# Regrouping the last two groups' gate, join and second normalisation across three engines

### Which function is being tuned?

```python
h = patches(x) @ W + b                          # 32 sequences x 92 tokens, D = 128
z = layernorm(h)
xn = z / max(norm(z) / sqrt(128), eps) * ln_g
u, v, base = split(silu(xn @ uv_w.T + uv_b))    # 256, 256, 128 wide
q, k = rope(base * gamma[i] + beta[i])
kern = square(relu((q @ k.T + w_bias[t - s]) / sqrt(128)))
h = h + (u * (kern @ v)) @ o_w.T + o_b + z
y = layernorm(h)
# one maximum of |y| over everything, one of |weight|; both go to fp8 (e4m3) and back
h = h + fp8(y * 448 / max|y|) @ fp8(weight * 448 / max|w|) * (the two scales)
```

### What does the change do?

- The last group's second gate product (u times kern @ v) is made in three pieces, one per tile, and the output products follow tile by tile. The output bias goes onto TensorE between the two halves of the kernel-times-values product, and the transposes of the sixth group's outputs go behind the output products.
- The scale and the rounding of the feed-forward weight go from step 5 and the last step to steps 1, 2 and 3.
- VectorE makes the negated mean; GpSimd multiplies it by the power for every group (`nmr2`), and makes the outputs by multiply and add instead of subtract and multiply. In the steps but the last two, the sine products come ahead of these outputs.
- The maximum of a group is taken one step later, ahead of the first gate.
- In the step ahead of the last, TensorE does the scores ahead of the swapped base product. In the last step, the statistics of the seventh group follow its join at once.

```diff
@@ -398,27 +400,28 @@
 
                 mm(ffn_ps[n][:, 0:NT * D], ident, h2[:, n * NT * D:(n + 1) * NT * D], start=True, stop=False)
 
-            def output_by_tile(g):
-
-                prods = prod[g.par], wo
-
-                def part(j, c):
-                    return mm(out_bank(j)[:, 0:D], prods[0][:, c, TILE[j]:TILE[j] + 128], prods[1][:, c, :],
-                              start=False, stop=(c == 1))
+            def output_bias(g):
 
                 pe.wait_ge(h2_ready, g.n)
                 pe.wait_ge(kern_ready, G)
                 pe.wait_ge(res_ready, G)
                 for j in range(NT):
                     mm(out_bank(j)[:, 0:D], ones2[:, :], row2[:, R_OB:R_OB + D], start=True, stop=False)
+
+            def output_by_tile(g):
+
+                prods = prod[g.par], wo
+
+                def part(j, c):
+                    return mm(out_bank(j)[:, 0:D], prods[0][:, c, TILE[j]:TILE[j] + 128], prods[1][:, c, :],
+                              start=False, stop=(c == 1))
+
                 pe.wait_ge(prod_ready, 2 * g.n + 1)
-                part(0, 0)
-                part(1, 0)
-                pe.wait_ge(prod_ready, 2 * g.n + 2)
-                part(0, 1).then_inc(o_tile_ready, 1)
-                part(1, 1).then_inc(o_tile_ready, 1)
-                part(2, 0)
-                part(2, 1).then_inc(o_tile_ready, 1)
+                for j in range(NT):
+                    part(j, 0)
+                for j in range(NT):
+                    pe.wait_ge(gate_tile, j + 1)
+                    part(j, 1).then_inc(o_tile_ready, 1)
 
             def base_product(g):
                 if g.there():
@@ -457,13 +460,15 @@
                 if k.n != 0:
                     base_product(g)
                 if g.last():
+                    scores(k)
+                if g.last():
 
 
                     pe.wait_ge(wswp_ready, 1)
                     pe.wait_ge(res_ready, g.n)
                     split_product(scores_bank(g)[:, 0:T], (wswp[:, 0, :], wswp[:, 1, :]),
                                   (xnTh[g.par][:, :], xnTl[g.par][:, :]), True, True).then_inc(swp_ready, 1)
-                if k.n != 0 and not k.last():
+                if k.n != 0 and k.n < G - 2:
                     scores(k)
                 if k.n != -1:
                     tokens(k + 3)
@@ -527,8 +532,8 @@
                             last = mm(per_batch(kv_ps[c], b), vv[g.par][:, b, c * 128:(c + 1) * 128],
                                       per_batch(kern[g.par], b), start=True, stop=True)
                         last.then_inc(kv_ready, 1)
-                if k.last():
-                    transpose_output(k + -2)
+                        if g.last() and c == 0:
+                            output_bias(g)
                 g = k + 1
                 if g.last():
 
@@ -546,6 +551,7 @@
                         pe.wait_ge(h2_ready, g.n)
                 if g.last():
                     output_by_tile(g)
+                    transpose_output(k + -2)
                 elif g.there():
                     to = so_ps[:, 0:NT * D].rearrange("p (j d) -> p j d", j=NT)
                     mm(to, ones2[:, :], row2[:, R_OB:R_OB + D].unsqueeze(1).to_broadcast([128, NT, D]),
@@ -722,7 +728,7 @@
                 g = k + -1
                 if k.last():
 
-                    act.wait_ge(offset2_ready, 1)
+                    act.wait_ge(poff_ready, g.n + 1)
                     for j in range(1, NT):
                         last = run(yn[g.par][:, j, :], h2[:, (g.n * NT + j) * D:(g.n * NT + j + 1) * D], ACT.Identity,
                                    scale=rr2[g.par][:, j:j + 1], bias=nmr2[g.par][:, j:j + 1])
@@ -732,7 +738,7 @@
 
             def step_past_last():
 
-                act.wait_ge(offset2_ready, 2)
+                act.wait_ge(poff_ready, G)
                 p = (G - 1) % 2
                 run(yn[p][:, NT - 1, :], h2[:, (G * NT - 1) * D:G * NT * D], ACT.Identity,
                     scale=rr2[p][:, NT - 1:NT], bias=nmr2[p][:, NT - 1:NT]).then_inc(yn_rest_ready, 1)
@@ -813,17 +819,19 @@
                     if g.late():
                         pool.wait_ge(yn_ready, g.n - 1)
                     nc.gpsimd.tensor_tensor(rr2[g.par][:, :], powin2[:, :], expo[:, 0:NT], ALU.pow).then_inc(pow2_ready, 1)
+                    wait(pool, pow2_ready, g.n + 1)
+                    wait(pool, nmean_ready, g.n + 1)
+                    nc.gpsimd.tensor_tensor(nmr2[g.par][:, :], nmean2[:, :], rr2[g.par][:, :], ALU.mult).then_inc(poff_ready, 1)
 
             def second_output(g):
 
                 if g.there():
-                    wait(pool, mean2, g.n + 1)
-                    wait(pool, pow2_ready, g.n + 1)
+                    wait(pool, poff_ready, g.n + 1)
                     wait(pool, amax_ready, g.n - 1)
                     wait(pool, yt_ready, g.n - 1)
                     for j in range(NT):
                         last = nc.gpsimd.tensor_scalar(yn[g.par][:, j, :], h2[:, (g.n * NT + j) * D:(g.n * NT + j + 1) * D],
-                                                       mv2[g.par][:, j, 0:1], rr2[g.par][:, j:j + 1], ALU.subtract, ALU.mult)
+                                                       rr2[g.par][:, j:j + 1], nmr2[g.par][:, j:j + 1], ALU.mult, ALU.add)
                     last.then_inc(yn_ready, 1)
 
             def first_powers(g):
@@ -843,19 +851,17 @@
                     first_powers(k + 3)
                 if (k + 1).last():
                     sines(k + 1)
-                second_powers(k + -1)
+                    second_powers(k + -1)
+                else:
+                    second_powers(k + -1)
+                    sines(k + 1)
                 if k.there() and not k.last():
                     second_output(k + -1)
-                if not (k + 1).last():
-                    sines(k + 1)
                 if k.last():
                     g = k + -1
-                    pool.wait_ge(mean2, g.n + 1)
-                    pool.wait_ge(pow2_ready, g.n + 1)
-                    pool.wait_ge(amax_ready, g.n - 1)
-                    pool.wait_ge(yt_ready, g.n - 1)
+                    pool.wait_ge(poff_ready, g.n + 1)
                     nc.gpsimd.tensor_scalar(yn[g.par][:, 0, :], h2[:, g.n * NT * D:(g.n * NT + 1) * D],
-                                            mv2[g.par][:, 0, 0:1], rr2[g.par][:, 0:1], ALU.subtract, ALU.mult).then_inc(yn_part_ready, 1)
+                                            rr2[g.par][:, 0:1], nmr2[g.par][:, 0:1], ALU.mult, ALU.add).then_inc(yn_part_ready, 1)
                 if k.n != -1:
                     first_powers(k + 3)
 
@@ -946,6 +952,14 @@
                     v.scalar_tensor_tensor(prod[g.par][:, c, :], kv_ps[c][:, 0:T], 1.0 / D, uT[g.par][:, c, :],
                                            ALU.mult, ALU.mult).then_inc(prod_ready, 1)
 
+            def gate_last_tile(j):
+
+                g = Group(0, G - 1)
+                lo, hi = (TILE[j] if j < NT - 1 else 2 * 128), min(TILE[j] + 128, T)
+                wait(dve, kv_ready, 2 * g.n + 2)
+                v.scalar_tensor_tensor(prod[g.par][:, 1, lo:hi], kv_ps[1][:, lo:hi], 1.0 / D, uT[g.par][:, 1, lo:hi],
+                                       ALU.mult, ALU.mult).then_inc(gate_tile, 1)
+
             def rotate(g, c):
                 if g.there():
 
@@ -980,29 +994,25 @@
 
             def second_means(g):
                 if g.there():
-                    wait(dve, yn_ready, g.n - 1)
-                    wait(dve, raw2, g.n + 1)
+                    wait_apart(dve, raw2, g.n + 1, con_in, 16)
                     for j in range(NT):
-                        last = v.bn_aggr(mv2[g.par][:, j, :], bn2[:, j, :])
+                        last = v.bn_aggr(mv2[:, j, :], bn2[:, j, :])
                     last.then_inc(mean2, 1)
 
             def second_variances(g):
                 if g.there():
                     wait(dve, mean2, g.n + 1)
-                    wait(dve, pow2_ready, g.n)
-                    v.tensor_scalar(powin2[:, :], mv2[g.par][:, :, 1], EPS, None, ALU.add).then_inc(powin2_ready, 1)
-
-            def second_offset(g):
-                if g.there():
-                    wait(dve, pow2_ready, g.n + 1)
-                    v.scalar_tensor_tensor(nmr2[g.par][:, :], mv2[g.par][:, :, 0], -1.0, rr2[g.par][:, :],
-                                           ALU.mult, ALU.mult).then_inc(offset2_ready, 1)
-                    if not (g + 1).there():
-
-                        for j in range(NT - 1):
-                            last = v.tensor_scalar(yn[g.par][:, j, :], h2[:, (g.n * NT + j) * D:(g.n * NT + j + 1) * D],
-                                                   mv2[g.par][:, j, 0:1], rr2[g.par][:, j:j + 1], ALU.subtract, ALU.mult)
-                        last.then_inc(yn_ready, 1)
+                    wait(dve, poff_ready, g.n)
+                    v.tensor_scalar(powin2[:, :], mv2[:, :, 1], EPS, None, ALU.add).then_inc(powin2_ready, 1)
```

(59 more changed lines are left out.)

### What does the profiler show before the change?

The page is one execution under the profiler, slowest core; times in us unless marked ns, Lnnn a source line. Parts: engine busy times, 40 slices in busy tenths (PEclk is TensorE's granted clock), DMA queues, the critical chain, the costliest instruction groups (busy, mean ns, idle before and its releaser), DMA issues. The chain is left out here.

```text
span 99.3 us, 2050 instructions
## 1 busy us (share of the span) xinstructions
PE 89.4 (90%) x660; PEld 80.4 (81%) x660; DVE 81.1 (82%) x279; ACT 63.0 (63%) x146; POOL 52.9 (53%) x62
## 2 busy tenths in 40 slices
PE   5996896999899999999999999899899999949960
PEld 1575784989799999999999999799799985528850
DVE  5698939799986986999698699489999988699940
ACT  3704798394394788399399758966836115897630
POOL 1596558127369838938974993891719255000000
PEclk9999999999999999999999999999999999999999
DMA  2950015023051005004201100300000000001595
GB/s 52 333 154 8 0 26 129 7 66 85 0 91 60 0 15 137 10 0 89 69 0 38 45 0 0 76 7 0 0 0 0 0 0 3 0 0 43 175 261 135
DMA packets 6492, 5.25 MB, mean 53 GB/s; under 512 B 849, under 2 KB 6353, under 8 KB 6482
## 3 DMA queue, kind: packets, MB, share of 16 engines
q1 hardware_dynamic: 6064, 4.93, 18.9%
q10 hardware_dynamic: 418, 0.20, 0.8%
HBM read 2.30 MB, written 1.51 MB: 38 GB/s over the span
## 5 line engine op out<-in xcount | busy, mean ns | idle before, releaser
L527 PE MATMUL bank<-kern,vv 92*128 92x92 f32 x128 | 15.6, 275 | 1.0 <-ACT kern L643 1.0
L527 PEld LDWEIGHTS bank<-kern,vv 92*128 92x128 f32 x128 | 14.9, 192 | 1.6 <-issue 1.6
L797 POOL TENSOR_TENSOR pcos<-base,con 128x368 f32<-128x368 f32 x8 | 7.8, 972 | 14.5 <-ACT base L625 14.5
L825 POOL TENSOR_SCALAR yn<-h,mv,rr 128x128 f32<-128x128 f32 x18 | 14.1, 795 | 1.0 <-POOL rr L815 1.0
L946 DVE SCALAR_TENSOR_TENSOR prod<-bank,uT 128x368 f32<-128x368 f32 x16 | 8.5, 536 | 5.2 <-PE bank L527 5.2
L625 ACT ACTIVATE uT<-bank 128x368 f32<-128x368 f32 x14 | 6.4, 475 | 9.2 <-PE bank L335 9.1
L815 POOL TENSOR_TENSOR rr<-powin,expo 128x3 f32<-128x3 f32 x8 | 7.2, 897 | 7.8 <-DVE powin L993 7.8
L556 PE MATMUL bank<-wo,prod 128*128 128x128 f32 x84 | 10.5, 275 | 0.0
L556 PEld LDWEIGHTS bank<-wo,prod 128*128 128x128 f32 x84 | 10.3, 191 | 0.0
L447 PEld LDWEIGHTS bank<-wtok,xT 128*128 128x128 f32 x48 | 7.2, 225 | 3.7 <-DMA xT<-patches 1.4
L838 POOL TENSOR_TENSOR rr<-powin,expo 128x6 f32<-128x6 f32 x7 | 9.6, 1374 | 1.0 <-DVE powin L1083 1.0
(11 more groups left out here) (152 smaller groups left out, 238.3 us busy)
## 6 DMA issues: line engine op xcount, KB each, us to landing
xT<-patches SPq DMA_DIRECT2D x8, 184.0 KB, 2.6
bswp<-base SPq DMA_DIRECT2D x14, 92.0 KB, 2.2
out<-h SPq DMA_DIRECT2D x7, 128.0 KB, 2.0
wuv<-uv_t SPq DMA_DIRECT2D x1, 320.0 KB, 3.2
out<-h SPq DMA_DIRECT2D x1, 224.0 KB, 2.7
out<-h SPq DMA_DIRECT2D x2, 112.0 KB, 2.4
con<-consts SPq DMA_DIRECT2D x1, 156.0 KB, 3.5
wo<-o_t SPq DMA_DIRECT2D x1, 128.0 KB, 3.4
```

The lines of the kernel that those rows point to most:

```text
L527: last = mm(per_batch(kv_ps[c], b), vv[g.par][:, b, c * 128:(c + 1) * 128], per_batch(kern[g.par], b), start=True, stop=True)
L825: last = nc.gpsimd.tensor_scalar(yn[g.par][:, j, :], h2[:, (g.n * NT + j) * D:(g.n * NT + j + 1) * D], mv2[g.par][:, j, 0:1], rr2[g.par][: ...
```

### How long did it take before?

| what | us |
|---|---|
| median of 3 runs (lowest, highest) | 101.99 (101.62, 102.95) |
| the profiled execution's own time | 101.45 |
| its span in the profile | 99.3 |
| TensorE busy in the span | 89.4 |
| VectorE busy in the span | 81.1 |
| ScalarE / GpSimd busy in the span | 63.0 / 52.9 |
| TensorE busy from 18 to 66 us | 47.21 of 48 |
| VectorE busy from 18 to 66 us | 40.22 of 48 |
| GpSimd busy from 18 to 66 us | 33.26 of 48 |

### Faster or slower?

| | before | after |
|---|---|---|
| median of 20 runs, us (lowest, highest) | 101.61 (101.24, 102.95) | 102.15 (101.82, 102.65) |
| the profiled execution's own time, us | 101.45 | 102.65 |
| its span, us | 99.3 | 100.5 |
| GpSimd / VectorE busy in the span, us | 52.9 / 81.1 | 49.0 / 83.1 |

What follows compares the result with a forecast made beforehand. TensorE (47.21 of 48 us busy) was to bound the loop, VectorE's order the last two groups. First tile join +0.8, VectorE's offsets -0.2, GpSimd's last offset +0.2, earlier rotations -0.2: 101.99 + 0.6 = 102.6 us, range 101.3 to 103.7.

Steps and rivals of the forecast that it cites:

- that work moved on the other engines inside the loop neither gains nor costs: Loop, 18 to 66 us: with TensorE busy 47.21 of 48 us, moved quantisation and GpSimd's multiplication gain or cost little.
- GpSimd's outputs end 0.55 us later: Sixth group's outputs: the offsets' multiplication (about 0.4 us) plus start gap delays them, and the seventh join, some 0.55 us.
- the bias on TensorE halts the last product until the seventh join and so delays the gates: Last kernel-times-values product: the output bias between its halves waits for the seventh join; first tile joins near 81.5, not 80.68.
- the forecast's 1.3: Last kernel-times-values product: halted by the bias, it finishes near 80.4 us instead of 79.08.
- The forecast's own list of that work: VectorE between seventh and first tile's join: statistics, first gate, means, variances, negated mean, three partial gates; about 3 us.
- The forecast's 0.2 for the offsets that leave VectorE there: Tail: VectorE no longer makes the offsets, -0.2 us.
- taking the rounding out of the last step only lets VectorE arrive earlier at the same wait for GpSimd: Last groups: the quantisation ended just ahead of VectorE's 0.24 us wait for GpSimd's outputs; removing it only brings earlier arrival.
- The named way to the other side: Last groups: seventh join starts near 77.3, tile gates overlap products, first tile joins 0.7 us sooner; time 101.3 us.

### Why was the prediction right in direction and wrong in its reason?

The forecast was 102.6 us, 0.6 slower than the 101.99 known then, with the loop at nothing and the loss in the last two groups. Measured were 102.15 against 101.61 us, a ratio of 1.0046. The time lies in the forecast range by luck: the loop, put at nothing, lost 0.8 to 1.1 us in the traces, and the last groups, put at 0.6 slower, gained 0.34.

**The main cause is VectorE's new order in the loop: the weight's rounding in steps 1 to 3, and the maximum of a group taken a step later, ahead of the first gate.** With these two put back and all else of the change kept, the kernel takes 101.58 us, 0.9993 of the kernel before (0.9969 to 1.0017), against 1.0046 (1.0032 to 1.0060) with the whole change; the two intervals do not meet. The products of kernel and values of groups 0 and 6, 50.66 us apart before and 51.76 changed, are then 50.76 apart.

How the two share it is less sharp. The rounding put back alone gave 101.98 us and 1.0021 (0.9994 to 1.0048). With TensorE's scores put back too it was 1.0025 (1.0003 to 1.0047); with the maximum put back as well, 0.9993 with the changed order of the scores and 0.9985 (0.9956 to 1.0013) with the old one. About half each is the reading, and single intervals overlap. In the changed kernel the maximum's old place was not tried with the rounding left in the loop.

**The failed step: that work moved on the other engines inside the loop neither gains nor costs.** It was argued from TensorE's 47.21 busy us of 48. That share told what bound the loop, not how far the next chain lay behind it. The row to read was VectorE's idle time: 0.89 us a step in front of the first gate, waiting for TensorE, and none from there to the join. The rounding went behind the gate, where the rotations, the join and TensorE's scores follow without slack: in step 2 the join came 5.04 us behind the start of the step's product of kernel and values instead of 4.57, and the scores waited for it. Put alone into the kernel before, the rounding costs 3.5% (105.32 us): steps 1 to 3, each counted from the product of kernel and values of one group to that of the next, take 9.67, 9.66 and 9.89 us instead of 8.5. The rest of the change takes most of that price away. A part is the earlier place of GpSimd's sine products: with these back behind the outputs the changed kernel took 102.94 us (ratio 1.0101). Another may be that the maximum moved from in front of the join into that idle time (0.41 us is left of it in step 2); no run had the rounding in the loop and the rest of the change with the maximum at its old place, so this is argued and not shown.

**The step that GpSimd's outputs end 0.55 us later was wrong in sign.** The offsets' multiplication was estimated at 0.4 us from two powers, of 3 and 6 columns; it took 0.19. The outputs, forecast at their old price, fell from 795 to 491 ns with the form that has no subtract; add then multiply took 467 ns, so the order of the two is not the reason. From VectorE's variance input to the end of the three outputs it is 2.78 us (74.99 to 77.77), before 3.64 (73.86 to 77.50).

**The step that the bias on TensorE halts the last product until the seventh join and so delays the gates was half wrong.** The product is halted, but for 0.43 us (2.35 us from start to end, 1.92 before) and not for the forecast's 1.3: the join that the bias waits for ended at 79.22 us, and the first half of the product at 79.42; the second half started at 79.67. And the gates are not delayed by it: with the bias behind the whole product they started 2.38 us behind the product's start, against 2.39, and the ratio was 1.0036 (1.0015 to 1.0057): VectorE's statistics, means and variances set the gates. The forecast's own list of that work was right: about 3 us from the seventh join to the first tile's, and it took 3.11 (78.66 to 81.77; 2.68 before).

**The last groups gained 0.34 us instead of losing 0.6.** From the product of the seventh group (group 6) to the spread of the maximum, which TensorE brings to all partitions there, the changed kernel takes 12.80 us, before 13.14. Of this, 0.20 lies behind the first tile's join: from there to the spread it is 4.38 or 4.39 us in all nine kernels with the new last groups, whether the rounding is in the last step or not, and 4.59 before. The forecast's 0.2 for the offsets that leave VectorE there has this size, though no run moved them alone. The other 0.14 lies ahead of that join. The seventh join comes 0.27 us behind the start of the last product instead of 0.84, and what stands between the two joins is 0.43 longer.

**The step that taking the rounding out of the last step only lets VectorE arrive earlier at the same wait for GpSimd was right for the kernel before.** There, with the rounding moved into the loop alone, the seventh join stayed 0.84 us behind the start of the last product, and the last groups took 13.15 us. With GpSimd's outputs ending sooner it no longer holds: the join stands 0.27 us behind in all four kernels with the new last groups and no rounding in the last step, and 0.27 to 0.70, 0.50 in the mean, in the five with it put back there.

The named way to the other side, 101.3 us through an earlier seventh join, came in part: that join is 0.57 us earlier behind the start of the last product, but the first tile's join only 0.14 and not 0.7, and the loop's loss is larger.

**Left open:** why the maximum's place costs 0.35 us in step 3. With the rounding put back that step takes 8.89 to 8.93 us in the three kernels with the maximum ahead of the gate, and 8.55 in the two with it back behind the rotations. In the three, VectorE reaches the fourth join with nothing to do, and the join starts 0.46 to 0.48 us behind the end of its output product, just as ScalarE ends the residual of a later group; with the maximum back it starts 0.13 us behind, while that residual runs. No semaphore of the program ties the two, and in one of the three kernels VectorE, idle too, started the third join 0.10 us behind its product with such a residual still running. The runs show the cost, and not its mechanism. Open, too, is how the whole price of the rounding alone, 3.5%, shrinks to the change's 0.46%: only the sine products' part was run.

### What carries over to other kernels?

Before filling an engine's idle time, look on which side of which wait it lies: 0.89 us in front of a gate does nothing for a rounding placed behind the gate. Even a maximum placed into that time was not free (0.35 us in step 3), so measure it. Moves that look independent can pay for each other: here the rounding alone cost 3.5%, and in company 0.46%. Where one engine is busy for 98% of a stretch, ask how soon the second chain becomes the first.

### What did the runs show of the hardware?

- A VectorE instruction that meets GpSimd's sine product is held until that product ends. With the rounding alone in the loop, the rotation of 42.01 us took 1.35 us, with the product from 41.99 to 42.97, against 0.59 alone. With the rounding put back, even an addition on 128x3 took 0.96 instead of about 0.17:

```profile
47.52 0.96 DVE L1093 TENSOR_SCALAR powin<-mv 128x3 f32<-128x3 f32 x1
...
47.49 0.96 POOL L812 TENSOR_TENSOR psin<-bswp,con 128x368 f32<-128x368 f32 x1 [0.26 <-DMA bswp<-base]
```

- The Trainium skill, page "SBUF — State Buffer", section "Who interferes with whom", says that a VectorE instruction with two inputs from SBUF contends with a GpSimd instruction that reads SBUF, under an exclusive lock. The rotation has two such inputs, and the sine product's numbers agree.
- GpSimd's outputs differ by form. In the kernel before (subtract and multiply) the rotation of 40.28 us took its 0.59 while an output ran until 40.74, which that rule of the Trainium skill alone would not give. In the changed kernel (multiply and add) the rotation of 58.52 took 0.76; three outputs ran from 57.58 to 58.88, and it ended 0.40 behind them, as it ended 0.39 behind the sine product above:

```profile
39.95 0.79 POOL L825 TENSOR_SCALAR yn<-h,mv,rr 128x128 f32<-128x128 f32 x1
40.28 0.59 DVE L954 SCALAR_TENSOR_TENSOR kT<-pcos,col,tk 128x368 f32<-128x368 f32 x1
...
57.58 1.30 POOL L833 TENSOR_SCALAR yn<-h,rr,nmr 128x128 f32<-128x128 f32 x3
58.52 0.76 DVE L968 SCALAR_TENSOR_TENSOR kT<-pcos,col,tk 128x368 f32<-128x368 f32 x1
```

- On GpSimd, a 128x128 output with two scalars per partition takes 795 ns as subtract and multiply (791 to 802 in the 18 of the kernel before), 491 as multiply and add, and 467 as add and multiply (means; the medians are 447 and 442, and single ones took up to 843). A multiplication of 128x3 takes 0.19 to 0.21 us, a power of the same size 0.86 (median).
